# Gate and up projections in two token halves on two sets of PSUM banks

## The edit

The loop over hidden chunks gets an inner loop over two token halves (`tsp`). Each half runs gate for its two slices, up for its two slices, and the reading of the four banks. The first half uses banks 0, 1 (gate) and 2, 3 (up), the second 4, 5 and 6, 7. Matmuls, their shapes, the instructions that empty the banks and the loads of weights are the same in number and kind.

```diff
         for hc in range(16):
             par = hc % 2
-            for kc in range(KC):
-                for tsx in range(NTS):
-                    bank = ps[tsx]
+            for tsp in range(2):
+              for kc in range(KC):
+                for tsx in (2 * tsp, 2 * tsp + 1):
+                    bank = ps[4 * tsp + (tsx - 2 * tsp)]
                     col = kc * T + tsx * 512
                     bank_prod(bank,
...
-            for kc in range(KC):
-                for tsx in range(NTS):
-                    bank = ps[4 + tsx]
+              for kc in range(KC):
+                for tsx in (2 * tsp, 2 * tsp + 1):
+                    bank = ps[4 * tsp + 2 + (tsx - 2 * tsp)]
...
-            for tsx in range(NTS):
-                i2 = tsx % 2
-                gb_, ub_ = ps[tsx], ps[4 + tsx]
+              for tsx in (2 * tsp, 2 * tsp + 1):
+                i2 = tsx - 2 * tsp
+                gb_, ub_ = ps[4 * tsp + i2], ps[4 * tsp + 2 + i2]
                 sb_b, ub_b = silu_b[i2], ucw_b[i2]
```

## What the kernel has to compute

```python
x = x + attn(layernorm(x))
# mixture of experts, xf = layernorm(x), D = 1024, H = 2048, E = 8
shared_out = (silu(xf @ sw1) * (xf @ sw3)) @ sw2
g = einsum('td,edh->teh', xf, w1)
u = einsum('td,edh->teh', xf, w3)
moe_out = einsum('te,teh,ehd->td', cw, silu(g) * u, w2)
out = x + moe_out + shared_out
```

## Baseline

| | before |
|---|---|
| Times of two runs (us) | 5315.44 and 5594.61, median 5455.02 |
| Profiled execution: time / span of its slowest core (us) | 5308.07 / 5306.5 |
| TensorE busy / VectorE / ScalarE | 79% / 31% / 11% of the span |
| Chain that ended last: TensorE / VectorE / ScalarE | 71% / 18% / 3% |
| DMA traffic, mean | 27 GB/s |
| Granted TensorE clock, mean of this core | 0.871 |

### Profiler output for the unedited kernel

How to read it: one execution, slowest core, us unless ns; L and a number is a source line. 1 busy time by engine, 2 the same in 40 slices (tenths; PEclk the granted TensorE clock), 3 DMA queues, 4 the chain that set the end, 5 groups by cost and what they waited for, 6 DMA issues and landing times.

```text
span 5306.5 us, 48198 instructions; the slowest of 8 cores (5293.5 to 5306.5 us)
## 1 busy us (share of the span) xinstructions
PE 4194.6 (79%) x16650; PEld 1687.2 (32%) x16650; DVE 1629.1 (31%) x2644; ACT 581.5 (11%) x933; POOL 521.4 (10%) x521
## 2 busy tenths in 40 slices
PE   5456666565646899899889899889899899889888
PEld 2111121111212333333333333333333333333333
DVE  4544434434362222222222222222222222222223
ACT  0002112222100100100100100100100100100100
POOL 1500000000042100000010100010100000000000
PEclk9677776666767999999999999999999999999997
DMA  4010000000103233333333233333233333333322
GB/s 90 0 12 4 4 0 4 4 4 0 16 0 32 28 33 34 30 33 34 31 32 35 29 33 34 29 32 36 29 34 33 30 32 34 31 32 32 32 24 76
DMA packets 480748, 142.99 MB, mean 27 GB/s; under 512 B 473738, under 2 KB 476154, under 8 KB 480514
## 3 DMA queue, kind: packets, MB, share of 16 engines
q0 software_dynamic: 475488, 122.72, 23.8%
q1 hardware_dynamic: 5026, 17.20, 0.9%
HBM read 254.15 MB, written 8.39 MB: 49 GB/s over the span
## 4 chain that ended last, share of the span: by engine, by line
PE 71%; DVE 18%; issue 5%; ACT 3%; DMA 1%; POOL 1%; DVEq 1%; ACTq 0%; SPq 0%; POOLq 0%
PE ps L866 20%; PE ps L927 19%; PE ps L879 17%; DVE s_sb L896 4%; DVE big L901 3%; PE ps L479 2%; DVE s_sb L615 2%; PE ps L580 2%; PE ps L585 2%; ACT s_sb L887 2%; PE ps L594 2%; PE ps L619 1%; ACT pT L606 1%; DVE xn_sb L351 1%; PE ps L455 1%
## 5 line engine op out<-in xcount | busy, mean ns | idle before, releaser
L866 PE MATMUL ps<-xn_sb,w_sb 128*128 128x512 bf16 x4608 | 1177.8, 409 | 310.1 <-ACT s_sb L887 299.5
L927 PE MATMUL ps<-big,w_sb 128*128 128x512 bf16 x4608 | 1015.2, 384 | 45.5 <-DVE big L901 45.5
L879 PE MATMUL ps<-xn_sb,w_sb 128*128 128x512 bf16 x4608 | 1018.0, 379 | 0.0
L896 DVE TENSOR_TENSOR s_sb<-ps,s_sb 128x512 bf16<-128x512 f32 x512 | 354.2, 692 | 1586.2 <-PE ps L879 1544.8
L866 PEld LDWEIGHTS ps<-xn_sb,w_sb 128*128 128x128 bf16 x4608 | 467.6, 104 | 1006.1 <-issue 579.6
L887 ACT ACTIVATE s_sb<-ps 128x512 bf16<-128x512 f32 x576 | 344.0, 597 | 3108.1 <-PE ps L866 1972.1
L220 POOL DMA_DIRECT2D w_sb<-w x360 | 333.9, 931 | 3249.2 <-PE ps L879 2241.0
L927 PEld LDWEIGHTS ps<-big,w_sb 128*128 128x128 bf16 x4608 | 455.4, 99 | 605.2 <-issue 74.2
L879 PEld LDWEIGHTS ps<-xn_sb,w_sb 128*128 128x128 bf16 x4608 | 450.9, 98 | 543.7
L935 DVE TENSOR_TENSOR x_sb<-x_sb,ps 128x512 f32<-128x512 f32 x288 | 197.9, 687 | 842.8 <-PE ps L927 820.2
L606 ACT ACTIVATE pT<-ps,negmh 128x512 bf16<-128x512 f32 x320 | 220.0, 688 | 696.9 <-DVE ps L600 428.1
(11 more groups left out here) (108 smaller groups left out, 1451.5 us busy)
## 6 DMA issues: line engine op xcount, KB each, us to landing
w_sb<-w POOLq DMA_DIRECT2D x288, 256.0 KB, 4.9
w_sb<-w POOLq DMA_DIRECT2D x72, 512.0 KB, 6.4
big<-x SPq DMA_DIRECT2D x4, 2048.0 KB, 15.5
out<-big SPq DMA_DIRECT2D x4, 2048.0 KB, 6.6
w_sb<-wv POOLq DMA_DIRECT2D x2, 1024.0 KB, 20.9
w_sb<-wq POOLq DMA_DIRECT2D x8, 256.0 KB, 5.6
w_sb<-wk POOLq DMA_DIRECT2D x8, 256.0 KB, 6.2
w_sb<-wo POOLq DMA_DIRECT2D x8, 256.0 KB, 10.2
```

The lines of the kernel that those rows point to most:

```text
L866: e.matmul(o, l, r, start=s0, stop=s1),
L879: e.matmul(o, l, r, start=s0, stop=s1),
L896: e.tensor_mul(o, i, c),
L927: e.matmul(o, l, r, start=s0, stop=s1),
```

## Timing with the edit

The edit saved 8.9% of the run time.

| | before | after |
|---|---|---|
| Median of the runs compared (us) | 5517.13 (10 runs, 5311.84 to 5940.33) | 4855.36 (11 runs, 4848.53 to 5479.48) |
| Ratio, 95% interval | | 0.9108 (0.9058 to 0.9159) |
| Profiled execution: time / span (us) | 5308.07 / 5306.5 | 4847.71 / 4846.2 |
| Expert stage in the trace, first gate matmul to first output transpose (us) | 1650.60 to 5231.11: 3580.5 | 1653.49 to 4770.29: 3116.8 |

In part of the executions, the cores of one die ran at a lower clock and longer; the ratio leaves these out, which is why the medians stand further apart than it says, and where a kernel has only such executions the other die's cores are read. The kernel became 8.9% faster. In the profiled executions the expert stage is shorter by 463.7 us and everything outside it the same within 4 us (1726.0 and 1729.4).

What follows compares the result with a forecast made beforehand. The prediction took TensorE to bound the expert stage, pausing there for its own results. About 300 us of pauses, 155 of half rate and 20 before down projections, about 475 off 5308 us, gave 4835 us, range 4785 to 4900.

Steps and rivals of the forecast that it cites:

- Stops: Gate matmuls to banks 2 and 3 wait for SiLU; these pauses sum to 310.1 us, of which about 300 would go.
- Half rate after stops: Gate group: matmuls right after the pause run at half rate in every other block; about 155 us would be gained.
- Shorter wait before the down projection: Down projection waits for two last products instead of four: about 2.3 us less for each of 9 experts, 20 us.
- off the 5308 us of the profiled run: Level from which the whole gain of about 475 us was taken: the profiled execution of the kernel before.
- One set is filled while the other is emptied: Gate and up: half the tokens use four banks while the other four are emptied, so the wait should vanish.
- That the clock holds without pauses: TensorE keeps its clock under unbroken work, as in the down projection: 512 matmuls in 112.75 us without a gap.

## Afterwards

### Where the prediction failed, and what it had right

The mechanism was right in the main: TensorE bounds the expert stage, and in the old order it stopped in each hidden chunk for gate banks 2 and 3, since the SiLU that empties them has two scratch buffers for four slices and waited for a product that could only start after the up block. **The main cause of the gain is that these stops, and the half rate that some of them set off, are gone: a hidden chunk takes 13.81 us in place of 16.35, or about 17.95 where half rate followed.** The idle time of the gate matmuls fell from 310.1 us to 16.6. A kernel that keeps the old order and banks but gives SiLU a scratch buffer for each of the four slices, so that none waits for a product of its own chunk, took 4873.45 us, a ratio to before of 0.9194 against the 0.9108 of the change. With three buffers, which leave one stop a chunk, it took 5041.72. The changed kernel with one wait for the last product put back into each chunk took 5279.8 us on cores 4 to 7, against 4841.0 on the same cores without the wait.

What failed is the size of two terms, the level from which the gain was taken, and one part of the reason. The gain of 463.7 us in the expert stage is made up as follows, from start times and granted clock in the two traces (the wait before the down projection from the idle time of its matmuls):

| Term | predicted | measured |
|---|---|---|
| Stops | about 300 us | 135 x (16.35 - 13.81) = 343 us |
| Half rate after stops | about 155 us | 93 us: 58 of 135 gate blocks, 1.60 us each |
| Shorter wait before the down projection | 20 us | 45.5 - 25.6 = 20 us |
| Rest (first chunk of an expert, down projection) | 0 | about 8 us |
| Sum | 475 us | 464 us |

- The step that failed most is "about 155 us of half rate": it measured 93 us, and the stops, put at 300 us, measured 343. The prediction took the stops from the idle column and the half rate from the difference of two busy sums, 1177.8 less 1018.0, as if all of it came after stops. A matmul's record is longer than the time to the next (0.38 us against 0.2158), so each stop hides 0.165 us in busy time; with two stops a chunk that is 2 x 135 x 0.165 = 45 us which belong to the stops. Some 22 us more are the first blocks of the nine experts, which start at half rate too (1.5 to 2.9 us more than at full rate), and these stay. 93 + 45 + 22 = 160. That the sum came out near, 475 against 464, is in part luck: 62 us too much and 43 us too little nearly cancel.
- The step "off the 5308 us of the profiled run" holds for executions like that one (predicted ratio 4835/5308 = 0.911, measured 0.9108; 4847.71 us in the profiled execution), and not for the level in the table of before. That table has a median of 5455.02, with an execution of 5594.61 in it, and by the measured ratio that would be 4968 us, above the stated range of 4785 to 4900.
- "One set is filled while the other is emptied" was not what helps. Both halves on one set of four banks took 4850.01 us, the same. What helps is that a pass has no more slices than SiLU has buffers; then the gate banks are emptied within the up block.
- That the clock holds without pauses was right: granted clock 1.00 over the 219.9 us after the first expert's first block, where the old order had 0.51 after a stop. The Trainium skill, page "TensorE: Matmul & The Clock Gate", section "A second HAM failure mode: psum-queue depth-cycling", tells of a kernel that cycles through PSUM banks and loses throughput as the clock falls and rises between groups of matmuls. The trace of before agrees, with 58 of 135 gate blocks slowed; and the runs size it: 93 us of 464, the smaller part.

### What to carry to other kernels

Where an engine fills PSUM banks for another, count the scratch buffers of the reader as well as the banks: a bank is free only when its reader could run, and here two buffers for four slices held up TensorE, while with smaller passes half of PSUM was enough (4850.01 us). Put the reading of a result one block of matmuls ahead of the bank's next use, by smaller passes or by more buffers. Take the price of a stop from start to start (16.35 against 13.81 us a chunk), since idle and busy columns share it out wrongly when records overlap.

### What was not expected of the hardware

Half rate did not follow every stop. After stops of 1.05 us, once a chunk (the old order with three SiLU buffers), it came in 0 of 135 blocks; after stops of 2.76 us, once a chunk (the changed kernel with a wait put back), in 35 of 135; after two stops of 1.26 and 0.95 us with one matmul between them (the kernel before) in 58 of 135. Nor does the length of the stop alone decide: the stop before the down projection of the changed kernel, of 2.76 us in seven of the nine experts and about 3.1 in the others, was followed by half rate in all nine. The granted clock in the slowed part was 0.50 to 0.51 and rose to 1.00 within the same block. Which of two equal stops is followed by half rate was not settled: of the stops of 2.76 us once a chunk, both kinds stand in the trace a chunk apart, with the same DMA traffic (149 and 152 GB/s).
